# A third threshold from a clamped Newton move, and flags added up by ScalarE's accumulator

**Trace summary.** One profiled execution on the slowest core, in us unless ns is written; L12 is line 12 of the kernel. 1 busy time (PEld: TensorE's weight loads), 2 busy tenths in 40 slices (PEclk: granted clock), 3 DMA queues, 4 the chain that ended last, 5 costly groups with the idle time before them and its releaser, 6 DMA issues.

```text
span 954.4 us, 13646 instructions
## 1 busy us (share of the span) xinstructions
PE 784.6 (82%) x3956; PEld 478.8 (50%) x3956; DVE 575.9 (60%) x1723; ACT 420.5 (44%) x1216; POOL 431.3 (45%) x1212
## 2 busy tenths in 40 slices
PE   0858787749996969798788988979889999796998
PEld 0435544535473723256554575546554455474546
DVE  1545463643332214988887948988989769933233
ACT  0422242313311106655747636777478778411320
POOL 1122202330400055876575668888557658830030
PEclk9978786968997869889967955565678878798899
DMA  9000000000000000000000000000000000000000
GB/s 330 8 1 0 1 1 1 0 1 0 1 1 0 3 0 1 1 2 2 1 3 1 4 1 2 2 2 2 1 2 2 1 2 2 2 12 12 1 0 23
DMA packets 7114, 10.36 MB, mean 11 GB/s; under 512 B 1216, under 2 KB 5952, under 8 KB 7008
## 3 DMA queue, kind: packets, MB, share of 16 engines
q1 hardware_dynamic: 7008, 9.23, 2.9%
HBM read 8.13 MB, written 1.05 MB: 10 GB/s over the span
## 4 chain that ended last, share of the span: by engine, by line
PE 42%; DVE 18%; POOL 6%; issue 6%; ACT 6%; DVEq 1%; ACTq 0%; POOLq 0%
PE ps L808 6%; PE ps L776 5%; PE ps L785 4%; PE ps L793 4%; DVE a_below L2055 3%; DVE a_below L2062 3%; PE ps L1503 3%; PE ps L1312 3%; PE ps L1523 3%; DVE a_m L2060 3%; ACT a_junk L1684 2%; PE ps L1447 2%; DVE a_y L2017 2%; DVE a_m L2064 2%; DVE a_mb L2110 2%
## 5 line engine op out<-in xcount | busy, mean ns | idle before, releaser
L1684 ACT ACTIVATE a_junk<-a_y,a_thr 128x260 bf16<-128x260 f32 (+3 forms) x256 | 141.0, 558 | 18.8 <-POOL a_thr L1809 18.8
L1706 ACT ACTIVATE a_prT<-ps 128x256 f32<-128x256 f32 (+3 forms) x128 | 48.5, 430 | 55.7 <-PE ps L1508 55.6
L785 PE MATMUL ps<-f_tm,b1l 128*128 128x512 f32 x128 | 67.9, 642 | 1.9 <-ACT f_aT L846 1.6
L2055 DVE SCALAR_TENSOR_TENSOR a_below<-a_y,a_thr 128x260 f32<-128x260 f32 (+3 forms) x128 | 66.9, 563 | 0.8 <-DVE xn L2123 0.8
L776 PE MATMUL ps<-xnT,w 128*128 128x512 f32 x128 | 66.7, 652 | 0.6 <-ACT f_aT L846 0.6
L2017 DVE TENSOR_SCALAR_CACHE_REDUCE a_y<-ps,a_little 128x260 f32<-128x260 f32 (+3 forms) x64 | 33.1, 547 | 54.5 <-PE ps L1450 39.4
L859 POOL TENSOR_TENSOR f_aT<-f_aT,f_wT 128x512 f32<-128x512 f32 x24 | 31.4, 1324 | 65.5 <-ACT f_aT L846 65.4
L2062 DVE MATCH_REPLACE8 a_below<-a_m,a_below 128x260 f32<-128x260 f32 (+3 forms) x128 | 60.3, 477 | 0.0
L846 ACT ACTIVATE f_aT<-ps,cols 128x512 f32<-128x512 f32 x48 | 31.6, 688 | 65.0 <-PE ps L785 64.9
L2060 DVE MAX8 a_m<-a_below 128x8 f32<-128x260 f32 (+3 forms) x128 | 56.7, 483 | 0.0
L2064 DVE MAX8 a_m<-a_below 128x8 f32<-128x260 f32 (+3 forms) x128 | 56.5, 481 | 0.0
(11 more groups left out here) (346 smaller groups left out, 1889.2 us busy)
## 6 DMA issues: line engine op xcount, KB each, us to landing
w2a<-in_w2a SPq DMA_DIRECT2D x1, 1536.0 KB, 13.8
w_in<-in_w_in SPq DMA_DIRECT2D x1, 1288.0 KB, 8.9
x<-in_x SPq DMA_DIRECT2D x1, 1024.0 KB, 5.1
w<-in_w SPq DMA_DIRECT2D x1, 1024.0 KB, 11.4
out<-x SPq DMA_DIRECT2D x8, 128.0 KB, 1.8
w_out<-in_w_out SPq DMA_DIRECT2D x1, 512.0 KB, 9.9
b1l<-in_b1l SPq DMA_DIRECT2D x1, 512.0 KB, 12.1
wq<-in_wq SPq DMA_DIRECT2D x1, 512.0 KB, 9.1
```

The source lines that it names most:

```text
L785: pe.matmul(self.hidden_bank(r, f), T.b1l[:, f * P:(f + 1) * P], self.tm[:, s, :], start=False, stop=True, skip_group_check=True).then_inc ...
L1684: act.activation(junk[:, u % 2, 0:width(g)], y[:, g % YR, u, 0:width(g)], ACT.Sign, bias=bias(u), scale=-1.0, accum_out=out[:, g % 2, u:u ...
L2055: dve.scalar_tensor_tensor(z, yu, thr2[:, q, u:u + 1], yu, ALU.is_lt, ALU.mult).then_inc(s_low, 1)
```

**Old kernel.**

| what | before |
| --- | --- |
| median time of 3 runs (lowest, highest) | 958.6 us (952.59, 959.11) |
| time of the profiled execution, its span | 956.17 us, 954.4 us |
| TensorE matmul busy | 784.6 us (82%) |
| VectorE busy | 575.9 us (60%) |
| ScalarE busy | 420.5 us (44%) |
| GpSimd busy | 431.3 us (45%) |
| 700 to 750 us: TensorE, VectorE, ScalarE, GpSimd busy | 43.47, 43.84, 41.25, 33.34 us |
| chain that ended last: TensorE, VectorE, GpSimd, ScalarE, issue | 42%, 18%, 6%, 6%, 6% |
| ScalarE: one count, one read of its accumulator (mean) | 558 ns, 193 ns |
| VectorE: one pass of eight maxima, one replace pass (mean) | 483 ns, 477 ns |

**Reference program.**

```python
scores = jnp.einsum('bhqd,bhkd->bhqk', q, k) / HEAD_DIM ** 0.5
scores = jnp.where(_causal_mask(S, Sk)[None, None], NEG_INF, scores)
topk_vals, topk_idx = jax.lax.top_k(scores, K)          # K = 64
masked = jnp.full_like(scores, NEG_INF).at[bi, hi, si, topk_idx].set(topk_vals)
attn = jax.nn.softmax(masked, axis=-1)
out = jnp.einsum('bhqk,bhkd->bhqd', attn, v)
```

**Patch.** The Newton move to the second threshold is taken from a base that `first_thresholds` prepares once per batch. Behind it, GpSimd prepares the base of the third threshold with four operations: the second threshold less a small share of what the first count was off by more than 16. The move to the third threshold is then 0.6 of a Newton step on what the second count is off by more than 3, in four operations. The fifth flag, the sum of four, is no longer formed on GpSimd: TensorE adds four flags, and ScalarE's copy adds them up in its accumulator. Two constant tiles are kept only for the first layer. The core of the diff:

```diff
@@ -28,7 +28,10 @@
 YR, ER = 5, 4
 DEPTH = 16
 AIM = TOPK - DEPTH // 2
-FAR = (DEPTH - 3.5) ** 2
+NEAR = 3.0
+WIDE_OFF = 16.0
+DAMP = 0.6
+EASE = 1.0 / 16
 SHIFT = 2.0
 DIAG = P + PRE
 FALL = 2.0 ** 100
...
@@ -1102,7 +1103,7 @@
         QN, KN, VN = QT * SEQ, KT * WMAX, TPB * KT * 2 * HPT * VW
         BIG, PER, EN = QN + KN + 2 * VN, TPB * AH, KT * TPB * GH * PRE
         big = sb("big", [P, BIG])
-        little = sb("little", [P, 3 * PER + EN + KT * HPT])
+        little = sb("little", [P, 6 * PER + EN + KT * HPT])
         bqs = sb("bqs", [P, QT])
         k_col = sb("k_col", [P, BATCH, KT])
         y = sb("y", [P, YR, GH, WMAX])
...
@@ -1156,9 +1158,11 @@
         c0 = sb("c0", [P, 2, GH])
         c1 = sb("c1", [P, 2, GH])
         c2 = sb("c2", [P, 2, GH])
-        w = sb("w", [P, 8, GH])
-        off0 = sb("off0", [P, 2, GH])
-        move = sb("move", [P, 2, GH])
+        inner0 = sb("inner0", [P, GH])
+        inner1 = sb("inner1", [P, GH])
+        move0 = sb("move0", [P, GH])
+        move1 = sb("move1", [P, GH])
+        base2 = sb("base2", [P, 2, GH])
         thr1 = sb("thr1", [P, 2, GH])
         thr2 = sb("thr2", [P, 2, GH])
         below = sb("below", [P, GH // 2, WMAX])
...
@@ -1167,9 +1171,8 @@
         place = sb("place", [P, GH, DEPTH - 1])
         picked = sb("picked", [P, 2, GH, DEPTH])
         thr = sb("thr", [P, 2, 2, GH])
-        bad = sb("bad", [P, 2, GH + 1])
+        bad = sb("bad", [P, 2, GH])
         least_next = sb("least_next", [P, GH])
-        two = sb("two", [P, 2])
         flags = sb("flags", [P, 2, GH + 1])
         left = below[:, 0, :]
         m8 = sb("m8", [P, ROUNDS, 8])
...
@@ -1234,7 +1237,7 @@
         block = ctx.enter_context(nc.Block())
         PAIRS = (2, 6)
         OB, HT, SC, TB = 0, 1, (2, 3), (4, 5)
-        TURNED, TAILS, BAD = ps[:, OB, 0:P], ps[:, OB, P:P + GH * PRE], ps[0:1, HT, 2 * P:2 * P + GH + 1]
+        TURNED, TAILS, BAD = ps[:, OB, 0:P], ps[:, OB, P:P + GH * PRE], ps[0:1, HT, 2 * P:2 * P + GH]
         GPT = AH // GH
         GPB = TPB * GPT
         ONES = 5
...
@@ -1689,7 +1692,8 @@
                 act.wait_ge(s_badp, g + 1)
                 if g >= 2:
                     act.wait_ge(s_mb, (g - 1) * GH)
-                act.activation(flags[0:1, g % 2, :], BAD, ACT.Copy).then_inc(s_flag, 1)
+                act.activation(flags[0:1, g % 2, 0:GH], BAD, ACT.Copy,
+                               accum_out=flags[0:1, g % 2, GH:GH + 1]).then_inc(s_flag, 1)
 
             def exponents(g):
                 b, t = place_of(g)[0:2]
...
@@ -1796,43 +1800,41 @@
                 pool.tensor_tensor(A.gain, A.var, T.tab[:, :, 1:2].to_broadcast([P, TPB, AH]), ALU.mult)
                 link(pool.tensor_tensor(A.mean2, A.var, T.tab[:, :, 0:1].to_broadcast([P, TPB, AH]), ALU.mult))
                 pool.tensor_tensor(A.shift, A.mean2, mean, ALU.subtract).then_inc(s_thr0, 1)
+                pool.tensor_scalar(A.gain2, A.gain, DAMP, None, ALU.mult)
+                pool.tensor_scalar(A.ease, A.gain, EASE, None, ALU.mult)
+                for t in range(TPB):
+                    ins = pool.tensor_scalar(A.start[:, t, :], A.gain[:, t, :], float(2 * AIM - (t + 1) * P - PRE), None,
+                                             ALU.mult)
+                link(ins)
+                link(pool.tensor_tensor(A.start, A.start, A.thr0, ALU.add))
 
             def newton(g):
 
                 b, t = place_of(g)[0:2]
-                q = g % 2
-                t0 = own_heads(ops[b].thr0[:, t, :], g)
+                q, middle = g % 2, float(width(g) - 2 * AIM)
                 if g >= 2:
                     pool.wait_ge(s_c1, (g - 1) * GH)
-                link(pool.tensor_scalar(off0[:, q, :], c0[:, q, :], float(2 * AIM - width(g)), None, ALU.add))
-                link(pool.tensor_tensor(move[:, q, :], off0[:, q, :], own_heads(ops[b].gain[:, t, :], g), ALU.mult))
-                pool.tensor_tensor(thr1[:, q, :], t0, move[:, q, :], ALU.add).then_inc(s_thr1, 1)
-
-            def secant(g):
+                link(pool.tensor_tensor(move0[:, :], c0[:, q, :], own_heads(ops[b].gain[:, t, :], g), ALU.mult))
+                pool.tensor_tensor(thr1[:, q, :], own_heads(ops[b].start[:, t, :], g), move0[:, :],
+                                   ALU.add).then_inc(s_thr1, 1)
+
+                link(pool.tensor_scalar(inner0[:, :], c0[:, q, :], middle - WIDE_OFF, middle + WIDE_OFF, ALU.max, ALU.min))
+                link(pool.tensor_tensor(inner0[:, :], c0[:, q, :], inner0[:, :], ALU.subtract))
+                link(pool.tensor_tensor(inner0[:, :], inner0[:, :], own_heads(ops[b].ease[:, t, :], g), ALU.mult))
+                pool.wait_ge(s_thr1, g + 1)
+                link(pool.tensor_tensor(base2[:, q, :], thr1[:, q, :], inner0[:, :], ALU.subtract))
+
+            def second_move(g):
 
                 b, t = place_of(g)[0:2]
-                q = g % 2
-                slope0 = own_heads(ops[b].gain[:, t, :], g)
-                off1, diff, square, far, rise, least, over, slope = (w[:, i, :] for i in range(8))
-                link(pool.tensor_scalar(off1, c1[:, q, :], float(2 * AIM - width(g)), None, ALU.add))
-                pool.tensor_tensor(diff, off1, off0[:, q, :], ALU.subtract)
-                link(pool.tensor_tensor(square, off1, off1, ALU.mult))
-                pool.tensor_tensor(least, diff, diff, ALU.mult)
-                pool.tensor_scalar(far, square, FAR, None, ALU.is_gt)
-                link(pool.tensor_tensor(rise, diff, move[:, q, :], ALU.mult))
-                pool.tensor_scalar(least, least, 1.0, None, ALU.max)
-                link(pool.tensor_tensor(far, far, off1, ALU.mult))
-
-                link(pool.tensor_tensor(over, least, T.minus1[:, 0:GH], ALU.pow))
-                link(pool.tensor_tensor(slope, over, rise, ALU.mult))
-                link(pool.tensor_tensor(slope, slope, slope0, ALU.add))
-                link(pool.tensor_scalar(slope, slope, 0.0, None, ALU.min))
-                link(pool.tensor_tensor(slope, slope0, slope, ALU.subtract))
-                link(pool.tensor_tensor(slope, slope, far, ALU.mult))
+                q, middle = g % 2, float(width(g) - 2 * AIM)
+                link(pool.tensor_scalar(inner1[:, :], c1[:, q, :], middle - NEAR, middle + NEAR, ALU.max, ALU.min))
+                link(pool.tensor_tensor(inner1[:, :], c1[:, q, :], inner1[:, :], ALU.subtract))
+                link(pool.tensor_tensor(move1[:, :], inner1[:, :], own_heads(ops[b].gain2[:, t, :], g), ALU.mult))
                 if g >= 2:
                     pool.wait_ge(s_c2, (g - 1) * GH)
                     pool.wait_ge(s_m16, (g - 1) * GH)
-                pool.tensor_tensor(thr2[:, q, :], thr1[:, q, :], slope, ALU.add).then_inc(s_thr2, 1)
+                pool.tensor_tensor(thr2[:, q, :], base2[:, q, :], move1[:, :], ALU.add).then_inc(s_thr2, 1)
 
             def lift_rows(g):
...
@@ -1868,9 +1870,7 @@
                 link(pool.tensor_tensor(thr[:, q, :, :], picked[:, :, :, 0], picked[:, :, :, 1], ALU.add))
                 link(pool.tensor_scalar(least_next[:, :], thr[:, q, 1, :], 0.0, None, ALU.max))
                 link(pool.tensor_tensor(least_next[:, :], least_next[:, :], thr[:, q, 0, :], ALU.subtract))
-                link(pool.tensor_scalar(bad[:, q, 0:GH], least_next[:, :], 0.0, None, ALU.is_ge))
-                link(pool.tensor_tensor(two[:, :], bad[:, q, 0:2], bad[:, q, 2:4], ALU.add))
-                ins = pool.tensor_tensor(bad[:, q, GH:GH + 1], two[:, 0:1], two[:, 1:2], ALU.add)
+                ins = pool.tensor_scalar(bad[:, q, :], least_next[:, :], 0.0, None, ALU.is_ge)
                 if few_keys(g):
                     link(ins)
                     link(pool.tensor_scalar(thr[:, q, 0, :], thr[:, q, 0, :], T.tab[:, t, 2:3], T.tab[:, t, 3:4],
...
@@ -1889,7 +1889,7 @@
                     find_rank(k - 3)
                 if valid(k - 1):
                     pool.wait_ge(s_c1, k * GH)
-                    secant(k - 1)
+                    second_move(k - 1)
                 if valid(k):
                     pool.wait_ge(s_c0, (k + 1) * GH)
                     newton(k)
...
@@ -2234,8 +2234,9 @@
         T.s_later = ctx.enter_context(nc.semaphore("s_later"))
         T.s_out = ctx.enter_context(nc.semaphore("s_out"))
         F = Ffn(nc, ctx, T, RUNS)
-        with nc.sbuf_tensor("w_in", [P, KD, IN_PROJ], F32) as w_in, nc.sbuf_tensor("w_out", [P, ET, DM], F32) as w_out:
-            T.w_in, T.w_out = w_in, w_out
+        with nc.sbuf_tensor("w_in", [P, KD, IN_PROJ], F32) as w_in, nc.sbuf_tensor("w_out", [P, ET, DM], F32) as w_out, \
+                nc.sbuf_tensor("upto", [P, P], F32) as upto, nc.sbuf_tensor("after", [P, P], F32) as after:
+            T.w_in, T.w_out, T.upto, T.after = w_in, w_out, upto, after
             T.pre_v = d["pre_v"]
             start_up(nc, T, d)
             mamba(nc, T)
```

More of the change, by code:

```diff
@@ L87, in place @@
     T.ones = sb("ones", [P, P])
-    T.upto = sb("upto", [P, P])
-    T.after = sb("after", [P, P])
```

(3 more changed lines are left out.)

**Effect.** The kernel now needs 0.54% more time.

The changed kernel takes 959.99 us (median of 20 runs, 957.39 to 963.58) against 957.26 us for the kernel before (20 runs, 947.5 to 966.87). The ratio is 1.0054, with a 95% interval from 1.0033 to 1.0076: it is slower by half a per cent. The ratio is that of fast executions alone, so it isn't the quotient of the two medians (1.0029), in which slower executions of the kernel before count. GpSimd lost its work as meant, and most of the waits for it went; VectorE gained work that nobody had put there.

A forecast was written before the change was run, and what follows sets the result against it. Several engines share the limit in the attention steps, VectorE and TensorE busy over four fifths of most. Three steps' 10.5 us plus 3 us for flags, less a third, gave 9 to 10 us saved: 949 us, range 938 to 959.

The forecast's parts named there:

- the shorter GpSimd chain: Attention steps, find_rank, secant, newton, lift_rows once per group: GpSimd sheds about 3.5 us per group, nearly all hidden.
- A flagged head: A row outside the sixteen values sends its head to a VectorE fallback; slower by over 1% at 0.11.
- The sum of the likeliest case: 10.5 us from three steps plus 3 us for flags, less a third for VectorE or TensorE: 9 to 10 us.
- The price of the fallback: Some seventeen VectorE passes per flagged head, about 8 us at 0.48 us each; four heads give about 981 us.
- the coarser third threshold: New move to the third threshold on GpSimd: might leave a row outside the sixteen values, flagging its head.
- GpSimd shed: GpSimd's busy time over 32 groups: about 3.5 us less per group, some 110 us in all, nearly all hidden.
- three steps: Attention steps at 381, 396 and 610 us: about 3.5 us back each, 10.5 us together.
- the secant's power: One 1.07 us operation of GpSimd's fifteen-operation secant; the chain of waits runs through it only in a few steps.
- Flags: TensorE's weight loads wait for GpSimd's flags, 6.5 us behind L1878 and 4.4 us behind L1873; 3 us gain added.

**Why the prediction was wrong.**

The prediction gave 949 us (938 to 959), faster by 9 to 10 us: the shorter GpSimd chain would shorten the few steps that it ends, and almost all of the rest would be hidden. A flagged head, with its fallback at about 8 us, was named as the way to lose, at a chance of 0.11 for a loss over 1%.

**The step that failed is the absence of a fallback.** The sum of the likeliest case holds no term for a flagged head, and gives no reason why there should be none. One head was flagged in the changed kernel, and its search on VectorE holds up the pipeline of groups by 10.5 us between the fourth and the fifth group. This is the main cause of the outcome: with one constant moved by 0.005, no line of the program added or taken away and no head flagged, the kernel takes 947.89 us instead of 959.99, and with the same single search forced into the kernel before, that one goes from 955.59 to 965.92 us.

**The price of the fallback was too low.** It was put at about 8 us, with which one flagged head would have made 957 us of the forecast 949; at the measured 10.5 us it makes 959.5. The 8 us came from the mean of all maximum and replace passes, 0.48 us, over all widths. Here the tile is 388 wide, a maximum took 566 ns, a replacement 546 ns with 92 ns to load its values, and behind the search came three short operations; with the loads of the flags into registers (0.30 us each) and their branches, VectorE was away from its usual work from 435.2 to 449.0 us. Not all of that is lost: the load of the next group's flags comes 10.5 us later for it.

**The cause given for a flag was wrong.** The prediction put it on the coarser third threshold. With the second threshold rounded as before, and the clamped move kept, no head is flagged (950.7 us). The new form, base + gain x count instead of first threshold + gain x (count - offset), equals the old one in algebra but not in the last bits of fp32. That the threshold hit a score exactly, so that a sum of signs counts one score as neither above nor below and no place for rank 64 matches, is argued, not read on the chip. Arithmetic fits it: worked out from the inputs by the kernel's formulas in double precision, the flagged head (head 10, the second of the fourth group) has in row 258 a third threshold less than 2e-6 from a score, at a value of 5.14, where one step of fp32 is 4.8e-7. In its other rows the distance is 1e-4 or more. In that row the second count lies within 3 of its aim, so the third threshold is the second one again. But nearness alone doesn't decide: a row of another head (row 335 of head 1, second sequence) comes out closer still, under 1e-6, and wasn't flagged. The same arithmetic finds the third counts inside the sixteen values in all rows that need a search (49 to 61 scores above, of 49 to 63 allowed), and in the flagged head well inside (51 to 59), which speaks against the coarser threshold once more.

**The gain had about the right size, but not by the steps forecast.** Without the fallback the change gains 7.7 us (947.89 against 955.59 us, ratio 0.9918), against the 9 to 10 forecast. GpSimd shed 92.1 us of busy time, 2.9 us per group, where 3.5 us and 110 us were forecast. The forecast counted the gaps between operations, which aren't busy time (by its own durations it is 3.25 us per group, 104 in all), and left out the preparation of the new bases, some 4 us in the two batches. That nearly all of it is hidden was right.

The forecast had three steps give back 3.5 us each, those in which the secant's power stood on the chain, at 381, 396 and 610 us. In the kernel with the constant moved, the lead over the kernel before grows by 0.6 us up to the first group's flags and by less than 0.1 us in the step around 610 us; only the place behind 396 us gives more. There, in the kernel before, the chain runs on GpSimd alone from 394 to 409 us, to the flags of the second group. TensorE waits for them until 408.70 us, and behind them come eight matmuls of a mixture layer (chain, start us, us, what):

```profile
408.45 0.20 POOL a_bad L1873
408.70 0.19 PE ps L1476 x2
...
412.28 5.96 PE ps L793 x8
```

In the changed kernel with the constant moved, the chain there runs on VectorE, from one group to the next:

```profile
395.94 1.32 DVE a_mb L2110 x4
...
404.08 0.32 DVEq L2096
...
411.14 1.07 DVE a_below L2055 x2
```

The step from the second to the third group's flags fell from 18.0 us (409.38 to 427.37) to 14.3 us (404.08 to 418.40). From there on the lead over the kernel before stays within 1 us of 4 up to the twenty-fourth group. But this step isn't a clean measure of the shorter chain, for the granted clock changed in it too (third last number; the kernel before, the changed kernel with the constant moved, then the kernel before with the flags' part alone):

```profile
409.38:427.37 17.99, 17.99 (x110) 9.38 (x106) 13.92 (x38) 9.55 (x34) 14.91 (x49) 0.81 0.01 2
```

```profile
404.08:418.40 14.32, 12.73 (x94) 7.00 (x92) 14.21 (x38) 9.31 (x33) 7.78 (x23) 1.00 0.01 2
```

```profile
407.82:421.88 14.06, 14.03 (x97) 7.62 (x96) 13.95 (x38) 9.05 (x33) 11.61 (x39) 1.00 0.01 2
```

In the kernel before, TensorE's clock was at the lower of its two levels, 0.50 (1.2 of 2.4 GHz), from 410.1 to 416.9 us, and the eight matmuls took 6.0 us there; in the two others, at 1.00, the eight took 3.7 us. And the flags' part alone, with the long secant kept, shortens the step as much. So the secant's share of this step isn't shown.

The timed runs point the same way for the whole. The mean granted clock of an execution is 0.83 in the median with the constant moved and 0.82 in the kernel before. Executions of both with a mean of 0.829 are only 1.3 to 2.5 us apart (948.07 to 948.45 against 949.72 to 950.59, three each); the rest of the 7.7 us goes with the higher clock. Whether the shorter chain raises the clock, by letting TensorE wait less, stays open. That the size came out near the forecast is thus in part luck. The cost of the fallback doesn't go with the clock: at a mean of 0.818, the kernel before takes 956.28 to 958.84 us and with the forced search 965.3 to 966.78.

**Flags: three us were added for them, none came.** In the changed kernel TensorE's weight loads waited 4.9 us for the flags instead of 10.9, but with the flags' part alone the kernel before takes 955.77 against 955.59 us, ratio 1.0007 (0.9969 to 1.0044), which leaves room for 3 us and shows none.

**What to carry to other kernels.**

A kernel with a data-dependent fallback has a cost that a profile of the common path can't show: before a change to the arithmetic ahead of it, price one fallback in the stretch where it would fall, and after the change count its instructions first, since an engine with more instructions than its diff explains has taken a branch. Equal formulas are not equal in fp32, and what a kernel does behind a threshold can turn on the last bits of it: here a change of rounding alone set off a search that took 10.5 us back, more than the 7.7 us that the change gains without it. An engine with 45% busy time that ends only a few steps gives back little: a fifth less work on GpSimd was worth under one per cent, and most of that went with a higher granted clock (0.83 against 0.82 in the median), so compare executions of equal clock too before such a gain is put down to a shorter chain.

**What the runs showed of the hardware.**

Reading a flag into VectorE's registers is dear beside the small operations around it: most loads took 0.30 to 0.31 us (up to 0.55), and behind the test of a head that isn't flagged 0.14 to 0.45 us more passed before the next instruction of the chain. TensorE's clock has two levels in these traces: behind the first of a row, the same 128x512 matmuls of the projection took 592 ns and started 0.43 us apart at a granted clock of 1.00, and took 1061 ns and started 0.85 us apart at 0.50. The Trainium skill, page "Trainium Architecture — The Big Picture", section "The five engines, in one table", gives 2.4 and 1.2 GHz; the ratio of the starts, 2.0, agrees. When the clock changes its level differs between profiles of like programs, and they part by 3 to 4 us at single groups and meet again: with the flags' part alone, the lead of 3 us over the kernel before was gone behind eight matmuls that took 6.23 us (granted clock 0.59) instead of 3.70 (1.00).
